# A decoder layer on one core: the time ahead of step 0 written out by engine, a second bank for one projection, five stages of codes, zeros in eight loads, sums of equal indices in one pass

## The chip, the core and the metric

The kernel runs on one core of a Trainium2 chip. The metric is the device time of one execution in microseconds (us). Three executions of the kernel before took 456.59, 458.99 and 460.17 us, median 458.99 us.

## The reference

Three sublayers, each with a residual and a layer norm. Everything is float32. The part that the change touches is the first sublayer and the preparation of the third.

```python
def attn(x, codes, scales, biases):               # x: 4 x 256 x 256, 16 heads of 128
    q = x @ (wq_codes * repeat(wq_scales, 32)) + bq        # 256 x 2048; k and v alike
    scores = einsum('bqhd,bkhd->bhqk', q, k) / sqrt(128)
    out = einsum('bhqk,bkhd->bqhd', softmax(scores), v).reshape(B, S, 2048)
    return out @ (wo_codes * repeat(wo_scales, 32)) + bo
x = layernorm(x + attn(x, ...))
x = layernorm(x + int8_expert(x, fside, ctx))     # two quantised products for each batch row
# third: a matrix of 8 experts, changed at 2048 drawn places (mask_idx), some of them drawn twice or more
deltas = softmax(expert_atom_weights) @ atoms               # 8 x 2048
weighted = deltas * sigmoid(importance)
out = xt @ W.T + segment_sum(xg * (routing weights of weighted), rows)
x = layernorm(x + ...)
```

## The kernel before

Each engine has a program of its own, written out by hand, with semaphores between them. The attention runs in 64 steps, one for each head of each batch row, numbered n from 0. Two heads share a unit, and the weights of two heads are prepared in groups of four (q, k, v, o), numbered c: SyncE (SP) loads codes and scales of group c into stage `c % STAGES`, VectorE multiplies them (`make`), ScalarE writes the high part (`high`), GpSimd or VectorE writes the rest (`lower`), and TensorE takes each product of float32 as three products of high and low parts (`three`, lines 658 to 660).

A step n of TensorE is: turn the probabilities of head n (`turn_probs`, L717), project q and k of head n + 3 (`project_qk`), project v (`project_v`), the output product of head n - 1 (`project_out`), the scores of head n + 2 (`scores`) and the weighted sum of head n (`weigh`). Between these lie six slots, `tail(PER * n + i)` with `PER = 6`, in which the other two sublayers and the preparation of the third are placed by tables of slot numbers. So slot s belongs to step s // 6.

Before step 0 the loop runs three steps from `FIRST = -3`, in which only some of these pieces exist. `project_qk` of head 1 waits there until VectorE has read the bank `qk_ps` of head 0 (`qk_low`), and the first one waits for the low parts of both the q group (GpSimd) and the k group (VectorE).

Of the third sublayer, slots 15 to 48 prepare a table of 65,664 rows of eight floats in memory: SyncE zeroes it (`ZERO_AT = 12`, one load of 2,052 KB, L421), TensorE makes the deltas (`ATOMS_MM = 24`, L949, four slots of four tiles), VectorE compares indices (`same`), TensorE sums the values of equal indices (`SAME_MM = 34`, L956, four slots of four tiles, float32 products which the chip runs as two passes each), VectorE finds doubles (`earlier`, `dup`), and GpSimd adds the sums into the table in 16 scatters, one a step, from slot 51. From slot 144 the table is read back into the wide matrix `wall`.

## Time and profile before

| | us |
|---|---|
| median of three executions | 458.99 |
| profiled execution | 458.85 |
| its span, first to last instruction | 457.1 |
| TensorE busy | 421.5 (92%) |
| VectorE busy | 341.2 (75%) |
| ScalarE busy | 293.2 (64%) |
| GpSimd busy | 250.7 (55%) |
| `turn_probs` of step 0 starts | 26.95 |
| `turn_probs` of step 9 starts | 91.18 |

The profiled execution's own time is 1.75 us above its span. Times in the trace count from the first instruction. The start of `turn_probs` marks the start of a step on TensorE, and the distances between these marks can be compared between two kernels of the same order of work. The granted clock is a share of 2.4 GHz: 1.00 is 2.4 GHz and 0.50 is 1.2 GHz.

### The profile page before, as it was taken

What the parts mean: (1) busy time and instruction counts of PE and PEld (TensorE: products, weight loads), DVE (VectorE), ACT (ScalarE), POOL (GpSimd) and SP (SyncE); (2) the same over time, 40 slices, a digit from 0 to 9 for tenths busy, and PEclk for the clock granted to TensorE, in tenths of its full rate; (3) what the DMA queues carried; (4) which work ended last, traced back from release to release, by engine and by line L of the source; (5) the groups of instructions that cost most, each with busy time, mean ns of one, the idle gap of its engine ahead of it and who ended that gap; (6) DMA issues with size and microseconds to landing.
All of it is one profiled execution on the core that took longest, in us unless ns stands there. A gap on an engine that the chain in (4) does not pass through costs nothing.

```text
span 457.1 us, 9065 instructions
## 1 busy us (share of the span) xinstructions
PE 421.5 (92%) x3127; PEld 394.9 (86%) x3127; DVE 341.2 (75%) x792; ACT 293.2 (64%) x760; POOL 250.7 (55%) x326
## 2 busy tenths in 40 slices
PE   5779999899999999999999999999999987999684
PEld 2768999799999999999989999989899986787473
DVE  1376946988887876778879878799889875675766
ACT  2275534577777679987778778778769764453421
POOL 5184423499988776877445463055575432724333
PEclk9998979999999999999999999999999998999869
DMA  4517899345565666001333341026423000000011
GB/s 137 138 52 230 190 132 239 94 87 111 115 108 118 139 176 210 2 1 47 94 95 114 113 106 27 1 70 102 122 66 93 2 1 0 1 1 0 2 47 46
DMA packets 41171, 39.21 MB, mean 86 GB/s; under 512 B 7165, under 2 KB 39645, under 8 KB 40669
## 3 DMA queue, kind: packets, MB, share of 16 engines
q1 hardware_dynamic: 38120, 36.62, 33.2%
q0 software_dynamic: 2624, 1.72, 2.3%
q8 instruction: 25, 0.41, 0.4%
q10 hardware_dynamic: 380, 0.30, 0.2%
q14 instruction: 22, 0.17, 0.1%
HBM read 35.39 MB, written 3.22 MB: 84 GB/s over the span
## 4 chain that ended last, share of the span: by engine, by line
PE 59%; DVE 15%; ACT 9%; POOL 8%; issue 7%; DMA 1%; ACTq 0%; POOLq 0%; DVEq 0%
PE qk_ps L658 5%; PE qk_ps L660 4%; PE qk_ps L659 4%; PE ptp L717 4%; PE out_ps L658 3%; PE score L658 3%; PE score L659 3%; PE score L660 3%; PE o_ps L658 3%; PE o_ps L660 3%; PE o_ps L659 3%; PE out_ps L660 3%; PE out_ps L659 3%; PE v_ps L658 2%; PE v_ps L659 2%
## 5 line engine op out<-in xcount | busy, mean ns | idle before, releaser
L516 POOL TENSOR_SCALAR prob<-prob,rinv 128x256 f32<-128x256 f32 x128 | 82.2, 678 | 114.5 <-DVE rinv L1315 114.4
L503 POOL TENSOR_TENSOR w_lo<-code,w_hi 128x512 fp32r<-128x512 f32 x55 | 79.8, 1453 | 29.8 <-ACT w_hi L1060 29.5
L658 PE MATMUL qk_ps<-xt_hi,w_hi 128*128 128x256 f32 x256 | 79.4, 310 | 6.7 <-DVE qk_lo L1321 3.0
L1321 DVE SCALAR_TENSOR_TENSOR qk_lo<-qk_ps,bias,qk_hi 128x256 fp32r<-128x256 f32 x128 | 55.8, 477 | 24.7 <-ACT qk_hi L1091 24.2
L660 PE MATMUL qk_ps<-xt_hi,w_lo 128*128 128x256 f32 x256 | 73.5, 287 | 0.0
L659 PE MATMUL qk_ps<-xt_lo,w_hi 128*128 128x256 f32 x256 | 73.4, 287 | 0.0
L1099 ACT ACTIVATE o_hi<-o_ps,bias 128x256 fp32r<-128x256 f32 x64 | 30.5, 477 | 58.2 <-PE o_ps L660 58.0
L1081 ACT ACTIVATE prob<-score,negmax 128x256 f32<-128x256 f32 x128 | 59.9, 478 | 7.6 <-DVE negmax L1333 7.4
L1091 ACT ACTIVATE qk_hi<-qk_ps,bias 128x256 fp32r<-128x256 f32 x128 | 54.0, 477 | 14.9 <-PE qk_ps L660 14.7
L658 PEld LDWEIGHTS qk_ps<-xt_hi,w_hi 128*128 128x128 f32 x256 | 49.8, 194 | 8.3 <-DVE qk_lo L1321 4.0
L1333 DVE TENSOR_REDUCE negmax<-score 128x2 f32<-128x512 f32 x64 | 43.6, 682 | 10.6 <-PE score L660 10.0
L659 PEld LDWEIGHTS qk_ps<-xt_lo,w_hi 128*128 128x128 f32 x256 | 50.1, 196 | 0.0
L660 PEld LDWEIGHTS qk_ps<-xt_hi,w_lo 128*128 128x128 f32 x256 | 49.9, 195 | 0.0
L1311 DVE TENSOR_TENSOR pt_lo<-ptp,pt_hi 128x512 fp32r<-128x512 f32 x64 | 44.0, 687 | 3.0 <-ACT pt_hi L1074 1.0
L1060 ACT CAST w_hi<-code 128x512 fp32r<-128x512 f32 x56 | 35.0, 629 | 15.9 <-DVE code L1296 11.5
L658 PE MATMUL out_ps<-w_hi,o_hi 128*128 128x256 f32 x128 | 39.9, 312 | 3.9 <-DVE o_lo L1328 3.9
L1328 DVE SCALAR_TENSOR_TENSOR o_lo<-o_ps,bias,o_hi 128x256 fp32r<-128x256 f32 x64 | 30.7, 479 | 15.3 <-ACT o_hi L1099 15.0
L717 PE MATMUL ptp<-ident,prob 128*128 128x128 f32 x256 | 39.0, 275 | 2.4 <-POOL prob L516 2.3
L1074 ACT CAST pt_hi<-ptp 128x512 fp32r<-128x512 f32 x64 | 37.7, 588 | 2.6 <-PE ptp L717 2.5
L658 PE MATMUL score<-qk_hi 128*128 128x256 f32 x128 | 37.8, 295 | 0.0
L658 PE MATMUL v_ps<-w_hi,xt_hi 128*128 128x256 f32 x128 | 37.6, 294 | 0.0
L1296 DVE TENSOR_TENSOR code<-code,scal 128x512 f32<-128x512 f32 x40 | 33.2, 831 | 4.8 <-DMA scal<-in_L_attn_wo_scales 3.8
(302 smaller groups left out, 1288.2 us busy)
## 6 DMA issues: line engine op xcount, KB each, us to landing
code<-in_L_attn_wq_codes SPq DMA_DIRECT2D x14, 256.0 KB, 2.6
code<-in_L_attn_wv_codes SPq DMA_DIRECT2D x14, 256.0 KB, 2.6
code<-in_L_attn_wo_codes SPq DMA_DIRECT2D x14, 256.0 KB, 2.8
scal<-in_L_attn_wo_scales SPq DMA_DIRECT2D x56, 64.0 KB, 2.5
scal<-in_L_attn_wq_scales SPq DMA_DIRECT2D x52, 64.0 KB, 3.6
code<-in_L_attn_wk_codes SPq DMA_DIRECT2D x13, 256.0 KB, 2.7
scal<-in_L_attn_wk_scales SPq DMA_DIRECT2D x52, 64.0 KB, 3.7
scal<-in_L_attn_wv_scales SPq DMA_DIRECT2D x52, 64.0 KB, 3.4
```

Source lines behind the costliest of these rows:

```text
L503: pool.tensor_tensor(weights(c, w_lo_sb), code[c % STAGES][:, :], weights(c, w_hi_sb).bitcast(F32), ALU.subtract).then_inc(w_lo["pool"], 1)
L516: pool.tensor_scalar(prob[n % 2][:, q, :], prob[n % 2][:, q, :], rinv[n % 2][:, q:q + 1], 1.0, ALU.mult, ALU.mult).then_inc(prob_made, 1)
L658: pe.matmul(dst, lh, rh, start=start, stop=False)
L659: pe.matmul(dst, lh, rl, start=False, stop=False)
L660: return pe.matmul(dst, ll, rh, start=False, stop=stop)
L717: last = pe.transpose(ptp[:, k, q * P:(q + 1) * P], prob[n % 2][:, q, k * P:(k + 1) * P], ident[:, :])
L1074: act.copy(flat(pt_hi), flat(ptp)).then_inc(pt_high, 1)
L1081: last = act.activation(prob[n % 2][:, q, :], score[:, q, :], ACT.Exp, bias=negmax[n % 2][:, q:q + 1], accum_out=rowsum[n % 2][:, q:q + 1])
L1091: act.activation(qk_hi[n % 2][:, m, :], qk_ps[:, m, :], ACT.Identity, bias=bias[:, at:at + 1]).then_inc(qk_high, 1)
L1311: dve.tensor_tensor(flat(pt_lo), flat(ptp), flat(pt_hi).bitcast(F32), ALU.subtract).then_inc(pt_low, 1)
L1321: dve.scalar_tensor_tensor(qk_lo[n % 2][:, m, :], qk_ps[:, m, :], bias[:, at:at + 1], qk_hi[n % 2][:, m, :].bitcast(F32), ALU.add, ALU.sub ...
L1333: dve.tensor_reduce(negmax[n % 2][:, :], score[:, :, :], AX.X, ALU.max, negate=True).then_inc(max_made, 1)
```

## The change

The loop no longer starts at -3. What lies ahead of step 0 is written out for each engine in an order of its own. TensorE gets eleven transposes of the identity whose result nobody reads (`keep_busy`), six ahead of the first transposes of x and five behind them. The q and k projection of head 1 goes into the bank `ptp` (`qk_bank`), and x of batch row 1 is turned in the bank `link`. Each projection waits only for its own group's low part.

`STAGES` is 5, and only the first three groups (`BLOCKED`) take their scales through TensorE. Loads of codes are placed three steps ahead of their `make` where they were two. The table's zeros go in eight loads of 513 floats a partition, five slots apart from slot 8. The deltas and the sums each take eight slots of two tiles. The sums of equal indices are now products of the one-pass kind (`same` and `halves` are `F32R`): the right-hand side has the high and low halves side by side, 16 columns, and VectorE makes the halves and adds the two results. Later slots move: `SCATTER_AT` 51 to 57, `RAW_AT` 144 to 150, `WALL_AT` 157 to 161, the loads of x for batch rows 2 and 3 to slots 54 and 66, those of the later sublayers' weights from slot 24 to 60. `tanh_t` shares the memory of `row`.

```diff
-STAGES = 3
+STAGES = 5
+BLOCKED = 3
-FIRST = -3
-    return FIRST - 1 if c < 3 else max(c - 5, -1) if c < 8 else c - 6 if c < 32 else c if c < 44 else c + 4
+    return -1 if c < 6 else c - 5 if c < 8 else c - 6 if c < 32 else c if c < 44 else c + 4
-    return "dve" if c == 1 else "pool"
+    return "dve" if c in (1, 5) else "pool"
-IDX_TURN, MIX_TURN, ATOMS_MM, SAME_MM = 15, 20, 24, 34
-ZERO_AT, FFN_IN = 12, 24
+IDX_TURN, MIX_TURN, ATOMS_MM, SAME_MM = 15, 20, 24, 36
+ZERO_AT, ZERO_BY, FFN_IN = 8, 5, 60
+X_IN = {2: 54, 3: 66}
-SCATTER_AT = 51
-RAW_AT = 144
-WALL_AT = 157
+SCATTER_AT = 57
+RAW_AT = 150
+WALL_AT = 161
+        halves = tenant(1, "halves", [P, NS_TILES, 2 * EXPERTS], F32R)
+        tanh_t = row
+        def qk_bank(n):
+            return ptp if n == 1 else qk_ps
...
-                        if max(prep_step(c) - 2, FIRST) == n:
+                        if max(prep_step(c) - 3, 0) == n:
                             load_group(sp, c)
+                for e in range(EXPERTS):
+                    if s == ZERO_AT + ZERO_BY * e:
+                        if e == 0:
+                            sp.wait_ge(zeros_made, 1)
+                        sp.dma_start(table.rearrange("(p a) e -> p (a e)", p=P)
+                                     .rearrange("p (e a) -> p e a", e=EXPERTS)[:, e, :], zeros[:, :]).then_inc(zeroed, 16)
...
             def turn_x(b, bank):
                 pe.wait_ge(x_in[b % 2], 16 * (b // 2 + 1))
+                if b == 1:
+                    wait_made(pe, 0)
...
+                if n % 2 == 0 and FIRST_UNIT[l] == u:
+                    wait_low(pe, 4 * l + m)
                 if m == 0:
-                    if n % 2 == 0 and FIRST_UNIT[l] == u:
-                        wait_low(pe, 4 * l)
-                        wait_low(pe, 4 * l + 1)
-                    if n:
+                    if n == 2:
+                        pe.wait_ge(qk_low, 2)
+                    elif n > 2:
                         pe.wait_ge(qk_low, 2 * n)
...
+                        for t in range(2 * part8, 2 * part8 + 2):
+                            last = pe.matmul(link_ps[:, 2 * t * EXPERTS:2 * (t + 1) * EXPERTS], same[:, t, :],
+                                             halves[:, t, :], start=True, stop=True)
...
+            def keep_busy(times):
+                for _ in range(times):
+                    pe.transpose(flat(v_ps)[:, 0:P], ident[:, :], ident[:, :])
             pe.wait_ge(consts, 2)
+            keep_busy(6)
             turn_x(0, flat(score))
+            keep_busy(5)
...
+            for n in range(2):
+                for m in range(2):
+                    project_qk(n, m)
+            scores(0)
+            turn_x(1, link_ps)
+            project_v(0, 0)
+            project_v(0, 1)
+            scores(1)
+            for m in range(2):
+                project_qk(2, m)
+            for n in range(STEPS + 1):
...
+                if s == ATOMS_MM + 10:
+                    dve.wait_ge(deltas_made, 8)
+                    then(dve.tensor_tensor(scaled[:, :], link_ps[:, 0:P], gates[:, :], ALU.mult))
+                    whole = scaled[:, :].rearrange("p (t e) -> p t e", e=EXPERTS)
+                    then(dve.tensor_copy(halves[:, :, 0:EXPERTS], whole))
+                    dve.tensor_tensor(halves[:, :, EXPERTS:], whole, halves[:, :, 0:EXPERTS].bitcast(F32),
+                                      ALU.subtract).then_inc(scaled_made, 1)
```

On TensorE at the first projection, before (the rows are the instructions in program order; `waits` names the semaphores ahead of one):

```order
L1011 MATMUL link<-block_rows,blocks 128x512 [waits blocks_in,blocks_made]
L1011 MATMUL out_ps<-block_rows,blocks 128x512 x2
L1013 MATMUL o_ps<-ident,brow 128x48 [waits b_in]
L658 MATMUL qk_ps<-xt_hi,w_hi 128x256 [waits w_lo_by_dve,xt_low,w_lo_by_pool,consts]
L659 MATMUL qk_ps<-xt_lo,w_hi 128x256
L660 MATMUL qk_ps<-xt_hi,w_lo 128x256
L658 MATMUL qk_ps<-xt_hi,w_hi 128x256
L659 MATMUL qk_ps<-xt_lo,w_hi 128x256
L660 MATMUL qk_ps<-xt_hi,w_lo 128x256
```

and now:

```order
L1036 MATMUL link<-block_rows,blocks 128x512 [waits blocks_in,blocks_made]
L1036 MATMUL out_ps<-block_rows,blocks 128x512
L1038 MATMUL o_ps<-ident,brow 128x48 [waits b_in]
L1040 MATMUL out_ps<-block_rows,blocks 128x512 [waits consts]
L671 MATMUL qk_ps<-xt_hi,w_hi 128x256 [waits xt_low,w_lo_by_pool]
L672 MATMUL qk_ps<-xt_lo,w_hi 128x256
L673 MATMUL qk_ps<-xt_hi,w_lo 128x256
L671 MATMUL qk_ps<-xt_hi,w_hi 128x256
L672 MATMUL qk_ps<-xt_lo,w_hi 128x256
L673 MATMUL qk_ps<-xt_hi,w_lo 128x256
L671 MATMUL qk_ps<-xt_hi,w_hi 128x256 [waits w_lo_by_dve]
L672 MATMUL qk_ps<-xt_lo,w_hi 128x256
```

The first projection's q half no longer waits for VectorE's low part of the k group, the third block product lies behind the bias, and the fillers stand ahead of these rows.

On TensorE at the border between head 0's and head 1's q and k projections, before:

```order
L659 MATMUL qk_ps<-xt_lo,w_hi 128x256
L660 MATMUL qk_ps<-xt_hi,w_lo 128x256
L658 MATMUL qk_ps<-xt_hi,w_hi 128x256 [waits qk_low]
L659 MATMUL qk_ps<-xt_lo,w_hi 128x256
L660 MATMUL qk_ps<-xt_hi,w_lo 128x256
L658 MATMUL qk_ps<-xt_hi,w_hi 128x256
```

and now:

```order
L672 MATMUL qk_ps<-xt_lo,w_hi 128x256
L673 MATMUL qk_ps<-xt_hi,w_lo 128x256
L671 MATMUL ptp<-xt_hi,w_hi 128x256
L672 MATMUL ptp<-xt_lo,w_hi 128x256
L673 MATMUL ptp<-xt_hi,w_lo 128x256
L671 MATMUL ptp<-xt_hi,w_hi 128x256
```

The wait on `qk_low` between the two heads is gone, because head 1 writes another bank.

On VectorE in steps 7 and 8, from `pt_lo` of step 7 on, before:

```order
L1311 TENSOR_TENSOR pt_lo<-ptp,pt_hi 128x512 [waits pt_high]
L1520 TENSOR_REDUCE dup<-earlier 128x8
L1315 RECIPROCAL rinv<-rowsum 128x2 [waits exp_made,dve_step]
L1296 TENSOR_TENSOR code<-code,scal 128x512 [waits w_in1]
L1516 TENSOR_TENSOR earlier<-same,before 128x1024 [waits masks]
L1321 SCALAR_TENSOR_TENSOR qk_lo<-qk_ps,bias,qk_hi 128x256 [waits qk_high,dve_step]
L1321 SCALAR_TENSOR_TENSOR qk_lo<-qk_ps,bias,qk_hi 128x256 [waits qk_high]
L1520 TENSOR_REDUCE dup<-earlier 128x8
L1337 TENSOR_TENSOR v_lo<-v_ps,v_hi 128x512 [waits v_high,dve_step]
L1333 TENSOR_REDUCE negmax<-score 128x2 [waits score_made]
L1328 SCALAR_TENSOR_TENSOR o_lo<-o_ps,bias,o_hi 128x256 [waits o_high]
L1311 TENSOR_TENSOR pt_lo<-ptp,pt_hi 128x512 [waits pt_high]
```

and now:

```order
L1355 TENSOR_TENSOR pt_lo<-ptp,pt_hi 128x512 [waits pt_high]
L1568 TENSOR_TENSOR earlier<-same,before 128x1024 [waits masks]
L1359 RECIPROCAL rinv<-rowsum 128x2 [waits exp_made,dve_step]
L1340 TENSOR_TENSOR code<-code,scal 128x512 [waits w_in3]
L1572 TENSOR_REDUCE dup<-earlier 128x8
L1365 SCALAR_TENSOR_TENSOR qk_lo<-qk_ps,bias,qk_hi 128x256 [waits qk_high,dve_step]
L1365 SCALAR_TENSOR_TENSOR qk_lo<-qk_ps,bias,qk_hi 128x256 [waits qk_high]
L1560 COPY scaled<-link 128x128 [waits sums_made]
L1561 TENSOR_TENSOR summed<-link,scaled 128x128 [waits dve_step]
L1568 TENSOR_TENSOR earlier<-same,before 128x1024 [waits masks]
L1381 TENSOR_TENSOR v_lo<-v_ps,v_hi 128x512 [waits v_high,dve_step]
L1377 TENSOR_REDUCE negmax<-score 128x2 [waits score_made]
```

The sums of equal indices, which were read in step 6, are read in step 7, and both `earlier` and one `dup` now stand in step 7, the second `dup` in step 8.

## Rows read from the trace of the kernel before

**Rows 1.** Busy time by stretch: busy us (instructions) by engine, then granted clock, DMA share, GB/s

```profile
35.20:38.60 3.40, 3.40 (x14) 2.60 (x12) 1.96 (x4) 1.94 (x4) 0.04 (x1) 0.50 0.61 176
59.10:65.90 6.80, 6.80 (x33) 6.55 (x32) 2.99 (x3) 0.26 (x1) 1.22 (x1) 0.50 1.07 129
65.90:85.37 19.47, 17.73 (x151) 17.53 (x149) 14.32 (x26) 11.05 (x30) 7.20 (x9) 1.00 0.80 191
91.18:200.00 108.82, 108.82 (x914) 108.44 (x915) 85.53 (x173) 86.55 (x221) 90.58 (x90) 1.00 0.49 112
```

**Rows 2.** Timeline of TensorE: start of steps 0, 1, 2, 4, 7, 8 and 9

```profile
26.95 0.27 PE L717 MATMUL ptp<-ident,prob 128*128 128x128 f32 x1
...
31.58 0.33 PE L717 MATMUL ptp<-ident,prob 128*128 128x128 f32 x1
...
40.90 0.27 PE L717 MATMUL ptp<-ident,prob 128*128 128x128 f32 x1
...
53.19 0.27 PE L717 MATMUL ptp<-ident,prob 128*128 128x128 f32 x1
...
78.72 0.27 PE L717 MATMUL ptp<-ident,prob 128*128 128x128 f32 x1
...
85.37 0.33 PE L717 MATMUL ptp<-ident,prob 128*128 128x128 f32 x1 [1.74 <-POOL prob L516]
...
91.18 0.33 PE L717 MATMUL ptp<-ident,prob 128*128 128x128 f32 x1 [0.36 <-POOL prob L516]
```

**Rows 3.** Waits of TensorE from 0 to 110 us: total, times, longest

```profile
PE qk_ps L658 <- DVE qk_lo L1321: 1.9, 1, 1.9
PE qk_ps L658 <- POOL w_lo L503: 1.8, 1, 1.8
```

**Rows 4.** Timeline of the opening: start, duration, instruction, idle before it

```profile
3.93 1.09 PE L667 MATMUL score<-ident,xb 128*128 128x128 f32 x4 [3.93 <-DMA xb<-in_x]
...
5.99 1.19 PE L1011 MATMUL link<-block_rows,blocks 4*128 4x512 f32 x1 [0.97 <-DMA block_rows<-in_L_attn_wk_scales]
...
7.83 3.62 PE L1011 MATMUL out_ps<-block_rows,blocks 4*128 4x512 f32 x4
...
12.16 0.55 PE L658 MATMUL qk_ps<-xt_hi,w_hi 128*128 128x256 f32 x1 [0.45 <-DVE w_lo L1301]
...
15.10 0.84 ACT L1091 ACTIVATE qk_hi<-qk_ps,bias 128x256 fp32r<-128x256 f32 x2 [1.88 <-PE qk_ps L660]
...
18.86 0.41 PE L660 MATMUL qk_ps<-xt_hi,w_lo 128*128 128x256 f32 x1
...
19.07 0.41 PE L658 MATMUL qk_ps<-xt_hi,w_hi 128*128 128x256 f32 x1
...
21.73 0.28 PE L659 MATMUL score<-qk_lo,qk_hi 128*128 128x256 f32 x1
...
21.85 0.28 PE L660 MATMUL score<-qk_hi,qk_lo 128*128 128x256 f32 x1
```

**Rows 5.** Timeline of VectorE from 71 to 82 us

```profile
71.81 0.69 DVE L1296 TENSOR_TENSOR code<-code,scal 128x512 f32<-128x512 f32 x1 [3.80 <-DMA scal<-in_L_attn_wo_scales]
...
77.90 1.94 DVE L1516 TENSOR_TENSOR earlier<-same,before 128x1024 f32<-128x1024 f32 x1
...
81.47 1.21 DVE L1520 TENSOR_REDUCE dup<-earlier 128x8 f32<-128x1024 f32 x1
```

**Rows 6.** Timeline of TensorE: one slot of deltas, one of sums, and what follows

```profile
55.61 1.06 PE L949 MATMUL link<-mix_t,atoms_imp 64*128 64x8 f32 x8
56.60 0.39 PE L658 MATMUL qk_ps<-xt_hi,w_hi 128*128 128x256 f32 x1
...
68.97 0.95 PE L956 MATMUL link<-scaled,same 128*128 128x8 f32 x8
69.78 0.36 PE L658 MATMUL score<-qk_hi 128*128 128x256 f32 x1
```

**Rows 7.** DMA issues from 35 to 90 us: times, KB each, us from issue to landing

```profile
table<-zeros SPq DMA_DIRECT2D x1, 2052.0 KB, 19.5
```

More of the change, by code:

```diff
@@ L73, in groups_at @@
 def groups_at(n):
-    return [c for c in range(3, NG) if prep_step(c) == n]
+    return [c for c in range(6, NG) if prep_step(c) == n]
 def lowered_by(c):
-    return "dve" if c == 1 else "pool"
+    return "dve" if c in (1, 5) else "pool"
 def count_by(who, c):
@@ L628, in _ @@
             lower(2)
-            for n in range(FIRST, STEPS + 1):
+            lower(3)
+            normalise(0)
+            lower(4)
+            normalise(1)
+            for n in range(STEPS + 1):
                 for c in range(8, NG):
@@ L1014, in _ @@
             pe.wait_ge(consts, CONSTS)
-            for n in range(FIRST, STEPS + 1):
-                if n == -1:
-                    turn_x(1, flat(ptp))
-                if 0 <= n < STEPS:
+            pe.matmul(first_banks[2], blocks, block_rows[:, 2, :], start=True, stop=True).then_inc(spread_first, 1)
+            for n in range(2):
[8 more added lines that the diff above has]
+                project_qk(2, m)
+            for n in range(STEPS + 1):
+                if n < STEPS:
                     turn_probs(n)
+                if n == 0:
+                    project_v(1, 0)
                 tail(PER * n)
@@ L1026, in _ @@
                 tail(PER * n + 2)
-                if 0 <= n + 2 < STEPS:
+                if 0 < n and n + 2 < STEPS:
                     project_v((n + 2) // 2, n % 2)
@@ L1251, in _ @@
             high(2)
-            for n in range(FIRST, STEPS + 1):
-                if n == -1:
-                    high_x(1, flat(ptp))
-                if 0 <= n < STEPS:
+            high_qk(0)
+            high_qk(1)
+            high(3)
+            exponentials(0)
+            high_x(1, link_ps[:, :])
+            high(4)
+            high_v(0)
+            exponentials(1)
+            high_qk(2)
+            high(5)
+            for n in range(STEPS + 1):
+                if n < STEPS:
                     high_probs(n)
                 tail(PER * n)
-                if 0 <= n + 1 < STEPS:
+                if 2 <= n + 1 < STEPS:
                     exponentials(n + 1)
@@ L1270, in _ @@
                 tail(PER * n + 5)
[L1271 removed]
+                if n < STEPS:
                     high_o(n)
@@ L1515, in tail @@
                         dve.wait_ge(masks, 3)
-                        then(dve.tensor_tensor(earlier[:, tiles, :], same[:, tiles, :],
+                        then(dve.tensor_tensor(earlier[:, tiles, :], same[:, tiles, :].bitcast(F32),
                                                before[:, :].unsqueeze(1).broadcast_to([P, 8, P]), ALU.mult))
@@ L1606, in _ @@
             dve.wait_ge(bias_ready, 1)
-            for n in range(FIRST, STEPS + 1):
-                if n == -1:
-                    low_x(1, flat(ptp))
-                if 0 <= n < STEPS:
+            low_qk(0)
+            make(3)
+            maxima(0)
+            low_qk(1)
+            inverse_sums(0)
+            make(4)
+            low_x(1, link_ps[:, :])
+            maxima(1)
+            low_v(0)
+            inverse_sums(1)
+            make(5)
+            low_qk(2)
+            lower(5)
+            for n in range(STEPS + 1):
+                if n < STEPS:
                     low_probs(n)
                 tail(PER * n)
-                if 0 <= n + 1 < STEPS:
+                if 2 <= n + 1 < STEPS:
                     inverse_sums(n + 1)
```

98 lines of the change are left out of this document (45 added, 53 removed).

## The prediction

> **What bounds the kernel now.** I read the busy times by stretch first. From 91.18 to 200 us TensorE is busy for all of 108.82 us at the granted clock 1.00 [rows 1]. It runs 914 instructions there, a step has 36 products and 4 transposes, so this is 22.9 steps of 4.75 us. VectorE needs 85.5 us for them, 3.7 us a step. In this regime TensorE sets the time and everything the change does ahead of it is moved one for one to the end. So the question is when step 9 starts, which is 91.18 us now.
>
> Then I read the starts of the steps [rows 2]. Step 0 starts at 26.95 us. If each of the nine steps up to 91.18 cost 4.75 us, they would take 42.8 us; they take 64.2. The excess of 21.4 us lies above all in step 1 (9.3 us) and in steps 4 to 6 (25.5 us). Two stretches run at the granted clock 0.50, which is 1.2 GHz: 3.4 us from 35.20 and 6.8 us from 59.10 [rows 1]. In the opening the products of 256 columns start 0.21 us apart at 18.86 and 0.12 us apart at 21.73 [rows 4]: until about 21.5 us TensorE is at 1.2 GHz too, although no record of the throttle says so. The waits name the rest: 1.9 us on the low part of q and k of head 0, 1.8 us on GpSimd's low weights in step 1, 1.7 us ahead of step 8 [rows 2, 3]. On VectorE the wait of 3.8 us for scales at 71.81 [rows 5] lies behind the transfer of zeros, which took 19.5 us to land [rows 7].
>
> **The change part by part.**
>
> *Opening to step 0.* The five fillers behind the transposes of x: four such transposes cost 1.09 us [rows 4], so five cost 1.35 us, and the block products start at 6.4 instead of 5.99 us. The six passes of the block products take 5.46 us to the end of the last (5.99 to 11.45), so with the bias TensorE is free at 11.8 us, the last pass draining beside what follows. The first projection starts at 11.9 instead of 12.16 us, as it needs only the q group. Twelve products at 0.21 us let ScalarE read it at 14.65 instead of 15.10 us. The projection of head 1 no longer waits 1.9 us for the bank: it ends at 17.0, and the scores of head 0 start their last product at 18.2 instead of 21.85 us. From there to step 0 it was 5.1 us [rows 2, 4]; now it holds the maxima, the exponentials, the copy of x of row 1, its low part and twelve products, by the durations of the same pieces 5.2 us. Step 0 starts at 23.4. In step 0 TensorE then waits some 1 us for the low part of head 2, which I put at 5.2 us against 4.6 before. **Step 1 starts at 28.6 instead of 31.58, a gain of 3.0 us.** The six fillers ahead of x lie in the 3.93 us that TensorE waits for x and cost nothing; without that cover they would cost 1.6 us. Bounds: 1 us (loads of groups 3 and 4, now in flight beside codes 1 and 2, delay the first groups) to 6.5 us (the clock, below).
>
> *Step 1.* With five stages group 4 and 5 are loaded ahead of step 0, so the wait of 1.8 us for their low parts goes, and with it the stretch at 0.50, which followed that idle time directly and cost half of 3.4 us. 9.3 us become 5.8 (4.75 and 1.0 for adding x by a float32 product): **a gain of 3.5 us**, between 1.8 (the clock falls all the same) and 3.6. Late next is the low part of head 3 on VectorE, which I have in the 5.8.
>
> *Steps 2 and 3* keep their work and took 12.3 us for 12.2 of work: no gain.
>
> *Steps 4 to 6.* A slot of deltas costs 0.99 us [rows 6]; four of them stood between single projections of 0.72 us, and the clock fell at 59.10. The same passes in eight half slots cost the same 3.9 us, but between two half slots lies as much other work as before between whole ones. Between sums (0.81 us a slot, also beside 0.72 us) the clock stayed at 1.00 [rows 1, 6], and the new mix has a smaller share of small products than that. I take it that the clock stays up: 3.4 us. The sums go from 32 passes of 0.10 us to 16; I price a pass of 16 columns at the same 0.10 us, so 1.6 us instead of 3.2 (bounds 1.0 and 3.2: a pass costs as much as a weight load and not less). Step 4 then takes 4.75 + 2.95 = 7.7, step 5 4.75 + 1.0 = 5.7, step 6 with six of eight half slots 4.75 + 1.2 = 5.95 us, together 19.4. They took 25.5 us. **Gain 6.1 us.**
>
> *Steps 7 and 8.* Here VectorE becomes the bound. It had 12.5 us for them (78.72 to 91.18) and was late from the wait for scales on. That wait goes, since zeros now come in eight pieces of 256 KB behind which a load waits little. But one `earlier` (1.94 us [rows 5]) moves from step 6 into step 7, and the read of the sums (two small operations, 0.6 us with a hop) with it. VectorE's work in steps 7 and 8 is 2 x 3.7, two `earlier` (1.9 and 1.2), two `dup` (1.21 each), 0.6 for the sums and 0.7 for the places: 13.8 us for 9.9 us of TensorE's work. It enters step 7 in time but leaves step 8 with its `low_qk` 0.4 us late, so 14.2 us. **Loss 1.7 us**; between a gain of 2.6 (VectorE's slack takes it all) and a loss of 2.5.
>
> *Rest.* Scatters, the read of the table and `wall` shift by a step or less in a stretch where TensorE never waits: nothing. If the cover goes, a late table is a wait on ScalarE, in the rival below. The other moved loads (x of rows 2 and 3, the later weights) are asked for over 50 us after they land.
>
> **Sum:** 3.0 + 3.5 + 6.1 - 1.7 = 10.9 us. Step 9 starts at 80.3 instead of 91.18. The profiled execution took 458.85 us, close to the median of 458.99, so the forecast is **447.9 us**.
>
> A rule of the skill speaks against one part. The trace shows TensorE busy from 5.99 to 11.4 us with products of four rows while it stayed at 1.2 GHz [rows 4], and it shows no stretch of transposes alone. The Trainium skill (TensorE: Matmul & The Clock Gate, Part 4: PE-mode transpose) says that transposes don't count as busy for the clock gate. By that the eleven fillers raise nothing and cost 0.4 us, which is the sum above, 447.9; if they count, it would be the first rival's 444.4.
>
> **The rivals.**
>
> *The fillers raise the clock early.* For it: the fillers and the transposes of x fill 1.6 to 6.4 us with one gap of 0.7. Against: the block products right behind left the clock at 1.2 GHz before. The block products would end at 8.6, the first projection start at 10.3 with its low weights (1.6 us earlier), take 1.4 instead of 2.6 (1.1), and the scores follow 0.8 sooner: 3.5 us more, **444.4 us**.
>
> *The clock falls again in steps 4 and 5* at the small products. It needs the half slots to act as the whole ones did. Price as before, 3.4 us: **451.3 us**. The pile-up on VectorE at its upper bound, or an opening that gains 1 us, give 449 to 450.
>
> *Slower: the clock stays at 1.2 GHz far into the steps.* The written-out opening leaves TensorE small gaps (1 us in step 0, some in the first projections), and the rise at 21.5 us came only at the end of 4.5 us of products without a gap. While it is low, a step costs 9.5 us instead of 4.75. It outweighs the gain of 10.9 once it lasts some 22 us past 18 us, to 40 us; at 50 us it gives **464 us**. Against it: from 11.9 us on TensorE has over 6 us of products in a row, more than it had before.
>
> *No change.* The loads ahead saturate the transfers (zeros, indices and groups together), VectorE waits for scales in each step, and steps 1 to 8 keep their excess; only the opening gains 3 us: **456 us**. Against it: twelve groups of 0.5 MB, 2.1 MB of zeros and 1.5 MB of indices and atoms over the 55 us from 23 to 78 are 175 GB/s, and the stretch to 85.37 us ran at 191 [rows 1].
>
> **How the numbers follow.** Forecast 0.57, fillers 0.18, clock falls or a larger pile-up 0.15, no change 0.05, slower 0.05. The range of 443.5 to 452.5 takes in the first three cases with the bounds of single terms. Under 1% (4.6 us) this kernel's three times can't be told apart. Faster by over 1% is below 454.4: 0.9; within 0.06; slower 0.04.
>
> **What would show it.** In the new profile: the second projection writes `ptp` with no wait ahead; `turn_probs` of steps 1, 2, 4, 7 and 9 at 28.6, 34.4, 46.6, 66.0 and 80.3 us; no granted clock of 0.50 between 20 and 80 us; no wait of VectorE on scales; VectorE without idle time in steps 7 and 8 while TensorE waits there some 4 us; and from step 9 to the end 365.9 us as before. It is wrong if the clock falls, if step 7 doesn't pile up, or if the tail behind 200 us, whose chains I take as untouched, moves.

## The result

| | before | after |
|---|---|---|
| median of four executions each, us | 459.38 | 452.26 |
| lowest and highest, us | 456.59, 460.17 | 451.80, 454.07 |
| profiled execution, us | 458.85 | 452.58 |
| its span, us | 457.1 | 450.8 |
| `turn_probs` of step 9, us | 91.18 | 80.56 |
| `turn_probs` of step 10, us | 95.98 | 88.58 |

The ratio of after to before is 0.986, with an interval of 0.9819 to 0.9900. The kernel is faster by 1.4%, and the span is 6.3 us shorter. The forecast was 447.9 us, 11 us of gain. The direction held and 4 to 5 us of the gain are missing.

I lay the marks of the steps beside those of before. The first table is worked out from the starts of `turn_probs`. Each row is a stretch between two marks.

| stretch | before, us | after, us | gain | forecast |
|---|---|---|---|---|
| start to step 1 | 31.58 | 27.72 | 3.86 | 3.0 |
| step 1 | 9.32 | 5.89 | 3.43 | 3.5 |
| steps 2 and 3 | 12.29 | 12.29 | 0 | 0 |
| steps 4 to 6 | 25.53 | 22.03 | 3.50 | 6.1 |
| steps 7 and 8 | 12.46 | 12.63 | -0.17 | -1.7 |
| **to step 9** | 91.18 | 80.56 | **10.62** | **10.9** |
| step 9 | 4.80 | 8.02 | -3.22 | 0 |
| step 10 to the end | 361.1 | 362.2 | -1.1 | 0 |

So step 9 started almost where it was forecast, and right behind that mark 3.2 us were lost, and 1.1 us later on. These are the marks on which the table rests, from the timeline of TensorE after (start, duration, what; they answer to [rows 2]):

```profile
27.72 0.60 PE L735 MATMUL ptp<-ident,prob 128*128 128x128 f32 x4
...
33.61 0.60 PE L735 MATMUL ptp<-ident,prob 128*128 128x128 f32 x4
...
45.90 0.60 PE L735 MATMUL ptp<-ident,prob 128*128 128x128 f32 x4
...
67.93 0.60 PE L735 MATMUL ptp<-ident,prob 128*128 128x128 f32 x4
...
76.26 0.39 PE L671 MATMUL v_ps<-w_hi,xt_hi 128*128 128x256 f32 x1 [0.69 <-DVE v_lo L1381]
80.56 0.66 PE L735 MATMUL ptp<-ident,prob 128*128 128x128 f32 x4 [0.88 <-POOL prob L526]
82.70 0.36 PE L671 MATMUL qk_ps<-xt_hi,w_hi 128*128 128x256 f32 x1 [1.49 <-DVE qk_lo L1365]
88.58 0.60 PE L735 MATMUL ptp<-ident,prob 128*128 128x128 f32 x4
```

The last four rows show three waits in a row, all of them behind VectorE in the end: for a low part of v, for probabilities that GpSimd scales by VectorE's `rinv`, and for the low part of q and k.

The busy times by stretch (columns as in [rows 1]):

```profile
15.40:83.60 68.20, 62.95 (x486) 58.02 (x486) 56.86 (x110) 39.37 (x106) 31.05 (x35) 1.00 0.75 162
83.60:87.00 3.40, 3.40 (x18) 3.40 (x17) 2.35 (x6) 2.25 (x8) 2.32 (x3) 0.50 0.77 251
...
67.93:88.58 20.65, 17.41 (x127) 16.36 (x126) 18.01 (x33) 11.19 (x29) 8.96 (x10) 0.92 0.55 122
```

Both stretches at the granted clock 0.50 of [rows 1] are gone. A new one of 3.4 us stands at 83.6, 0.9 us behind the wait of 1.49 us. In steps 7 to 9 (the last row) VectorE is busy 18.01 of 20.65 us.

VectorE and GpSimd in these steps (two timelines; the first answers to [rows 5]). `rinv`, the reciprocal of the sum of a head's probabilities, is made by VectorE, and GpSimd scales the probabilities by it:

```profile
69.79 1.21 DVE L1568 TENSOR_TENSOR earlier<-same,before 128x1024 f32<-128x1024 f32 x1
...
71.71 1.21 DVE L1572 TENSOR_REDUCE dup<-earlier 128x8 f32<-128x1024 f32 x1
...
74.27 1.21 DVE L1568 TENSOR_TENSOR earlier<-same,before 128x1024 f32<-128x1024 f32 x1
...
77.71 1.21 DVE L1572 TENSOR_REDUCE dup<-earlier 128x8 f32<-128x1024 f32 x1
78.95 0.17 DVE L1359 RECIPROCAL rinv<-rowsum 128x2 f32<-128x2 f32 x1
...
80.56 1.21 DVE L1577 TENSOR_TENSOR place<-place_f,idx_f 128x16 uint32<-128x16 f32 x1
81.69 0.86 DVE L1365 SCALAR_TENSOR_TENSOR qk_lo<-qk_ps,bias,qk_hi 128x256 fp32r<-128x256 f32 x2
```

```profile
79.22 1.29 POOL L526 TENSOR_SCALAR prob<-prob,rinv 128x256 f32<-128x256 f32 x2 [5.38 <-DVE rinv L1359]
80.47 1.26 POOL L513 TENSOR_TENSOR w_lo<-code,w_hi 128x512 fp32r<-128x512 f32 x1
```

No row of VectorE from 69.18 to 85 us has idle time in front of it. Two `earlier`, two `dup` and the work on the places lie between 69.79 and 81.8. GpSimd stands idle 5.38 us for `rinv`. The last of VectorE's extra operations, 16 elements a partition, takes 1.21 us. It starts at 80.56, within GpSimd's `w_lo` of 80.47 to 81.73, and `qk_lo`, for which TensorE waits, begins when it is over. The four operations on the places together take 2.1 us (79.62 to 81.69), where the forecast had 0.7.

The opening (timeline of TensorE, answers to [rows 4]):

```profile
1.58 1.54 PE L1027 MATMUL v_ps<-ident 128*128 128x128 f32 x6 [1.58 <-POOL ident L482]
3.85 1.12 PE L683 MATMUL score<-ident,xb 128*128 128x128 f32 x4 [0.73 <-DMA xb<-in_x]
4.76 1.27 PE L1027 MATMUL v_ps<-ident 128*128 128x128 f32 x5
6.20 2.04 PE L1036 MATMUL link<-block_rows,blocks 4*128 4x512 f32 x2 [0.17 <-DMA block_rows<-in_L_attn_wk_scales]
...
15.09 0.40 PE L672 MATMUL ptp<-xt_lo,w_hi 128*128 128x256 f32 x1
15.30 0.30 PE L673 MATMUL ptp<-xt_hi,w_lo 128*128 128x256 f32 x1
15.44 0.28 PE L671 MATMUL ptp<-xt_hi,w_hi 128*128 128x256 f32 x1
15.56 0.28 PE L672 MATMUL ptp<-xt_lo,w_hi 128*128 128x256 f32 x1
```

The second projection goes into `ptp` with no wait ahead. The spacing of its products falls from 0.21 to 0.12 us at 15.4: there the clock rises to 2.4 GHz, inside the second projection, where before it rose at 21.5. That place differs from one profiled execution to the next: in the eight kernels below that keep the second bank and show one rise only there, the narrow spacing begins between 14.7 and 18.6 us, and step 1 starts between 26.95 and 28.71.

One half slot of deltas and one of sums, with what follows (timeline of TensorE, answers to [rows 6]):

```profile
55.54 0.61 PE L967 MATMUL link<-mix_t,atoms_imp 64*128 64x8 f32 x4
56.08 0.39 PE L671 MATMUL qk_ps<-xt_hi,w_hi 128*128 128x256 f32 x1
56.30 0.28 PE L672 MATMUL qk_ps<-xt_lo,w_hi 128*128 128x256 f32 x1
...
63.25 0.28 PE L974 MATMUL link<-halves,same 128*128 128x16 f32 x2
63.39 0.36 PE L671 MATMUL qk_ps<-xt_hi,w_hi 128*128 128x256 f32 x1
63.59 0.28 PE L672 MATMUL qk_ps<-xt_lo,w_hi 128*128 128x256 f32 x1
```

A half slot of deltas holds TensorE for 0.54 us. The wide products that follow stand 0.22 instead of 0.12 us apart once, and the last wide product ahead of the second half slot of this step starts 0.21 instead of 0.12 us before it (56.78 and 56.99): 0.73 us in all. A half slot of sums holds it 0.14 us and costs some 0.1 us behind it.

### The profile page after: what moved, and what is told of

It is laid out like the page before. It is cut to its first block, busy times and chain, and to the rows that moved or that the text cites. A ratio compares the mean times of both kernels' runs of the same rounds, so it can differ in the third digit from the quotient of the medians.

```text
span 450.8 us, 9064 instructions
## 1 busy us (share of the span) xinstructions
PE 419.7 (93%) x3122; PEld 391.3 (87%) x3122; DVE 343.9 (76%) x796; ACT 293.2 (65%) x760; POOL 248.1 (55%) x325
## 3 DMA queue, kind: packets, MB, share of 16 engines
HBM read 35.39 MB, written 3.22 MB: 86 GB/s over the span
## 4 chain that ended last, share of the span: by engine, by line
PE 61%; DVE 17%; ACT 9%; issue 6%; POOL 5%; DMA 1%; ACTq 0%; POOLq 0%; DVEq 0%
PE qk_ps L671 5%; PE qk_ps L673 4%; PE qk_ps L672 4%; PE ptp L735 4%; PE score L671 3%; PE score L672 3%; PE score L673 3%; PE o_ps L671 3%; PE out_ps L671 3%; PE o_ps L673 3%; PE o_ps L672 3%; DVE qk_lo L1365 3%; PE out_ps L673 3%; PE out_ps L672 3%; ACT prob L1117 2%
## 5 line engine op out<-in xcount | busy, mean ns | idle before, releaser
L526 POOL TENSOR_SCALAR prob<-prob,rinv 128x256 f32<-128x256 f32 x128 | 79.6, 642 | 113.2 <-DVE rinv L1359 113.2
L513 POOL TENSOR_TENSOR w_lo<-code,w_hi 128x512 fp32r<-128x512 f32 x54 | 78.2, 1450 | 26.8 <-ACT w_hi L1096 26.6
L671 PE MATMUL qk_ps<-xt_hi,w_hi 128*128 128x256 f32 x252 | 77.9, 309 | 3.9 <-DVE qk_lo L1365 3.4
L673 PE MATMUL qk_ps<-xt_hi,w_lo 128*128 128x256 f32 x252 | 72.0, 286 | 0.0
L672 PE MATMUL qk_ps<-xt_lo,w_hi 128*128 128x256 f32 x252 | 71.9, 285 | 0.0
L671 PEld LDWEIGHTS qk_ps<-xt_hi,w_hi 128*128 128x128 f32 x252 | 48.6, 193 | 7.3 <-DVE qk_lo L1365 3.2
L672 PEld LDWEIGHTS qk_ps<-xt_lo,w_hi 128*128 128x128 f32 x252 | 48.9, 194 | 0.0
L673 PEld LDWEIGHTS qk_ps<-xt_hi,w_lo 128*128 128x128 f32 x252 | 48.7, 193 | 0.0
L671 PE MATMUL o_ps<-pt_hi,v_hi 128*128 128x256 f32 x128 | 36.6, 286 | 0.0
```

The costliest lines, as they stand in the source:

```text
L513: pool.tensor_tensor(weights(c, w_lo_sb), code[c % STAGES][:, :], weights(c, w_hi_sb).bitcast(F32), ALU.subtract).then_inc(w_lo["pool"], 1)
L526: pool.tensor_scalar(prob[n % 2][:, q, :], prob[n % 2][:, q, :], rinv[n % 2][:, q:q + 1], 1.0, ALU.mult, ALU.mult).then_inc(prob_made, 1)
L671: pe.matmul(dst, lh, rh, start=start, stop=False)
L672: pe.matmul(dst, lh, rl, start=False, stop=False)
L673: return pe.matmul(dst, ll, rh, start=False, stop=stop)
```

## The experiments

Ten kernels ran, in three groups, each group on one chip. Seven executions of the kernel before ran beside each of the first two groups and eighteen beside the third, and each ratio is against those. "After" is the changed kernel, and its steps are those of its one profiled execution. The four questions are: what takes steps 7 to 9 so long, what each part of the opening brings, what cut slots cost, and which of three edits keeps VectorE from waiting for scales.

### The pile-up on VectorE

```diff
-                for half, at in ((0, SAME_MM + 6), (1, SAME_MM + 10)):
+                for half, at, dup_at in ((0, 32, 38), (1, 44, 50)):
...
-                    if s == at + 2:
+                    if s == dup_at:
...
-                if s == SAME_MM + 14:
+                if s == 56:
```

> The changed kernel with VectorE's search for doubles taken apart: first earlier in slot 32 (step 5), first dup in 38 (step 6), second earlier in 44 (step 7), second dup in 50 (step 8), places in 56 (step 9); the reads of the sums stay in step 7. Theory (the pile-up on VectorE in steps 7 and 8 delays TensorE, and the idle time behind it brings the clock to 1.2 GHz in step 9): steps 7 to 9 take 14.6 to 15.5 us instead of 20.65, no granted clock of 0.50 near 84 us, and the time falls by 5 to 6 us to about 446.5. Rival (VectorE is late there for another reason, such as sharing memory with GpSimd or transfers): the steps stay over 18 us and the gain is under 2 us.

Measured: 446.10 us (445.16 to 447.57, four executions), ratio 0.9744 (0.9709 to 0.9778). Steps 7 to 9 took 15.12 us, after 20.65. From the timeline of VectorE, the busy times by stretch, and the mark of step 10:

```profile
80.04 0.17 DVE L1577 TENSOR_TENSOR place<-place_f,idx_f 128x16 uint32<-128x16 f32 x1
```

```profile
66.15:81.27 15.12, 14.93 (x127) 14.73 (x126) 13.71 (x30) 11.06 (x29) 7.62 (x9) 1.00 0.59 131
```

The same 127 instructions of TensorE now take 14.93 us of 15.12, at the clock 1.00, and VectorE has 13.71 us of work beside them instead of 18.01. The operation on the places takes 0.17 us where no GpSimd operation lies beside it. The theory stands: with the work taken apart, 5.5 us of steps 7 to 9 are gone, and the fall of the clock with them. The experiment doesn't part two things: it takes work away from VectorE in these steps, and it moves the operation on the places out of GpSimd's `w_lo`, which by itself takes 1.04 us off VectorE, right ahead of the operation that TensorE waited for in step 9. So sharing the memory with GpSimd, which was the rival, had a part in the pile-up. Outside these steps, 1.8 us come from an earlier step 0, 20.95 instead of 22.73, of which below, and 1.8 us were given back in steps 13 to 16, where TensorE waited 1.1 us for probabilities that GpSimd scaled behind its scatters.

The same, with both `earlier` and the scatters earlier still:

```diff
-                for half, at in ((0, SAME_MM + 6), (1, SAME_MM + 10)):
+                for half, at, dup_at in ((0, 32, 36), (1, 38, 44)):
...
-                if s == SAME_MM + 14:
+                if s == 50:
...
-SCATTER_AT = 57
-RAW_AT = 150
-WALL_AT = 161
+SCATTER_AT = 51
+RAW_AT = 144
+WALL_AT = 157
```

> The search for doubles earlier still: earlier in slots 32 and 38, dup in 36 and 44, places in 50, so that steps 5 and 6, which the deltas and sums lengthen on TensorE, carry it; scatters, read of the table and wall then go back to slots 51, 144 and 157 as before the change. Theory: steps 7 to 9 take 14.6 to 15.0 us, and steps 32 and 33, which take 11.9 us in the changed kernel and 11.15 before, take 11.15 again: 0.8 us less than the first experiment, about 445.3, or 2.9% less than before. Rival (the longer steps 32 and 33 come from something else): they stay at 11.9 and the time is that of the first experiment, 446.

Measured: 446.44 us (445.17 to 447.46), ratio 0.9721 (0.9688 to 0.9754). The span was 443.4 us, the shortest of all. From the start of step 0 to the start of step 63, which leaves the opening and the end out, it took 341.8 us, the first kernel 343.7 and after 347.7. In its timeline TensorE waits for nothing from step 7 to step 9, and `turn_probs` stand at 67.78, 73.03, 77.77 and 82.76. It also settles the loss behind step 30, for which after's and its own timeline of TensorE show the wait ahead of `turn_probs` of step 34:

```profile
201.78 0.66 PE L735 MATMUL ptp<-ident,prob 128*128 128x128 f32 x4
206.77 0.63 PE L835 MATMUL out_ps<-ident,s_t 128*128 128x128 f32 x4 [0.61 <-ACT x L1189]
208.67 0.60 PE L735 MATMUL ptp<-ident,prob 128*128 128x128 f32 x4
```

```profile
195.82 0.60 PE L735 MATMUL ptp<-ident,prob 128*128 128x128 f32 x4
200.34 0.63 PE L835 MATMUL out_ps<-ident,s_t 128*128 128x128 f32 x4 [0.20 <-ACT x L1189]
202.23 0.60 PE L735 MATMUL ptp<-ident,prob 128*128 128x128 f32 x4
```

With the table's later slots as before, step 32 takes 4.75 and step 33 6.41 us, as in the kernel before, and not 5.02 and 6.89. So the 0.76 us lost there came from moving the scatters, the read of the table and `wall` by a step or less; which of the three wasn't tried. The 0.8 us that this was forecast to bring against the first kernel can't be seen in the medians.

### The opening

The eleven fillers left out:

```diff
-            keep_busy(6)
...
-            keep_busy(5)
```

> The changed kernel without the eleven filler transposes. Theory (the fillers did nothing for the clock; it rose at 15.7 us because the second projection no longer waits): the products of the first projection still start at half speed 0.21 us apart, the clock rises between 15 and 18 us, step 1 starts within 0.5 us of 27.7 and the time moves by less than 1 us. Rival (the fillers brought the rise forward): the rise comes over 2 us later and step 1 starts 1 to 3 us later.

Measured: 450.67 us (449.94 to 451.61), ratio 0.9847 (0.9815 to 0.9878). The spacing falls to 0.12 us at 15.8, as in after, and step 0 starts at 21.97 instead of 22.73. Steps 7 and 8 take as long as in after, but the clock doesn't fall at 84 us and step 9 takes 6.54 instead of 8.02 us:

```profile
79.80 0.65 PE L735 MATMUL ptp<-ident,prob 128*128 128x128 f32 x4 [0.90 <-POOL prob L526]
...
86.34 0.60 PE L735 MATMUL ptp<-ident,prob 128*128 128x128 f32 x4
```

The difference of 1.48 us is what that fall costs. It is less than half of the 3.4 us, since products stand 0.21 us apart at the low clock and 0.12 at the high one.

The fillers left out of the best kernel (the two edits above together):

> The kernel with the search for doubles earlier and the old slots of the tail, without the eleven fillers. In the first experiment the clock was at full speed from 5.6 to 9.0 us, behind the fillers, which the first run of the changed kernel did not show. Theory (the fillers raise the clock in some executions and lower the time by up to 2 us there, depending on when they meet the throttle): this one is 0 to 1.5 us slower than with them, step 1 at 26.9 to 27.9 us. Rival (they only delay the block products by 0.2 us): equal within 0.5 us or a little faster.

Measured: 446.94 us (445.45 to 447.33), ratio 0.9715 (0.9679 to 0.9751), the same as with fillers. On average they bring nothing that can be measured here. In single executions something else was seen once. These are the busy times by stretch of the profiled execution of the first kernel above, with fillers:

```profile
0.00:5.50 5.50, 3.39 (x15) 2.92 (x15) 0.08 (x1) 1.87 (x2) 4.43 (x19) 1.00 0.55 149
5.50:8.90 3.40, 3.37 (x9) 1.09 (x7) 1.99 (x3) 0.62 (x1) 0.77 (x7) 1.00 1.10 257
8.90:15.70 6.80, 5.99 (x28) 6.00 (x29) 2.76 (x5) 2.70 (x8) 2.03 (x2) 0.50 1.12 247
```

There the first record of the clock, at 5.5 us, is 1.00, right behind 15 transposes and with nothing else done on TensorE before. Ahead of it there is no record, and the 1.00 in the first row is no reading. The block products took half their usual time (1.12 instead of 2.04 us for two). At 8.9 us the clock fell for 6.8 us, and all in all step 0 started 1.8 us earlier. In the other eight profiled executions with fillers full clock is first seen between 14.7 and 21.4 us (21.4 in the kernel with one bank, at most 18.6 in the others), in the two without them at 15.9 and 17.4. The Trainium skill (TensorE: Matmul & The Clock Gate, Part 4: PE-mode transpose) says that a transpose doesn't count as busy in the way a product does. In the eight traces the products of four rows behind the transposes run at half speed, which agrees with it; in the one above they run at full speed with nothing but transposes before them, and there the measurement counts.

The second bank left out:

```diff
         def qk_bank(n):
-            return ptp if n == 1 else qk_ps
+            return qk_ps
...
-                    if n == 2:
-                        pe.wait_ge(qk_low, 2)
-                    elif n > 2:
+                    if n:
                         pe.wait_ge(qk_low, 2 * n)
```

> The changed kernel with head 1's q and k projection in the bank qk_ps again, so that it waits until VectorE has read head 0's. Theory (the second bank moves the clock's rise forward, since the products then come without a gap): the wait of 1.9 us ahead of head 1's projection returns, the clock rises 2 to 6 us later than 15.7, and step 1 starts at 30 to 32 us instead of 27.7, which costs 2.5 to 4 us in all. Rival (the wait is covered by the chain to the probabilities): step 1 starts within 1 us of 27.7.

Measured: 454.66 us (453.02 to 455.54), ratio 0.9881 (0.9842 to 0.9921). From its timeline of TensorE:

```profile
16.73 0.58 PE L671 MATMUL qk_ps<-xt_hi,w_hi 128*128 128x256 f32 x1 [1.92 <-DVE qk_lo L1362]
...
21.41 0.37 PE L671 MATMUL v_ps<-w_hi,xt_hi 128*128 128x256 f32 x1
21.61 0.28 PE L672 MATMUL v_ps<-w_lo,xt_hi 128*128 128x256 f32 x1
21.73 0.28 PE L673 MATMUL v_ps<-w_hi,xt_lo 128*128 128x256 f32 x1
```

The wait of 1.9 us is back, products stay 0.21 us apart until 21.6, and step 1 starts at 30.69 instead of 27.72, 3.0 us later. Against the eight other kernels with the bank whose clock rose once, of 26.95 to 28.71, it is 2.0 to 3.7 us. So what these traces show is about the wait of 1.9 us. What lies above that goes with where the clock rises, which differs by itself from one trace to the next (14.7 to 18.6 us with the bank, 21.6 without). That the bank moves the rise forward fits them all, and one trace without the bank doesn't show by how much.

### Whole slots against half slots

```diff
-                    if s == ATOMS_MM + part8:
+                    if part8 < 4 and s == ATOMS_MM + part8:
...
-                        for t in range(2 * part8, 2 * part8 + 2):
+                        for t in range(4 * part8, 4 * part8 + 4):
```

> The changed kernel with the deltas in four whole slots of four tiles, as before. Theory (the whole slots brought the clock down, the half slots saved it, but a cut costs 0.2 us a slot): without a fall of the clock steps 4 and 5 would take 14.2 us instead of 15.3; with the fall, which I expect, 17.0 to 17.5, and the time is 2 us more. Rival (the fall at 59 us was luck of its phase and not due to the whole slots): no granted clock of 0.50 in steps 4 and 5 and 1 us less.

Measured: 450.92 us (449.91 to 454.33), ratio 0.9856 (0.9800 to 0.9912), so on the whole the same as after. Inside it, the two steps with the deltas take 12.40 and 4.81 us, 17.21 in all; after 15.33. From its timeline of TensorE and the busy times by stretch:

```profile
50.55 1.05 PE L967 MATMUL link<-mix_t,atoms_imp 64*128 64x8 f32 x8
...
52.83 1.87 PE L967 MATMUL link<-mix_t,atoms_imp 64*128 64x8 f32 x8
```

```profile
51.90:58.70 6.80, 6.80 (x33) 6.55 (x32) 3.24 (x4) 0.11 (x1) 1.28 (x1) 0.50 1.12 160
```

The clock falls at 51.9, in front of the fourth slot. The whole slots themselves are cheaper: four at some 1.18 us are 4.7, eight half slots at 0.73 are 5.8. With two steps of 4.75 us, 17.21 leaves 3.0 us for the clock. Cutting the slots buys 3.0 us of clock for 1.1 us of switches, and 17.21 less 15.33 is the 1.9 us that remain. The clock fell at the whole slots in both kernels that have them, the kernel before and this one, and in none of the ten profiled kernels with half slots did it fall in steps 4 and 5. The 2 us that the expectation put on the whole time weren't seen. At the end it came out even, since the later steps 7 to 9 had no fall of the clock at 84 us here (step 9 took 6.53 us).

### Stages, zeros, and the lead of the loads

Each of the first two edits of this group undoes one part alone:

```diff
-STAGES = 5
+STAGES = 3
```

> The changed kernel with three stages of codes instead of five; the loads are still placed three steps ahead but wait for the group three before. Theory of the prediction (five stages take the waits for scales and for the low weights in step 1 away): VectorE waits 1 to 4 us for scales in steps 0 to 8, TensorE waits for low weights in step 1, and the time is 2 to 4 us more. Rival (the order of the opening and the eight loads of zeros do it alone): within 0.5 us of the changed kernel.

Measured: 450.97 us (449.19 to 454.26), ratio 0.9857 (0.9801 to 0.9914). Step 1 took 5.89 us, exactly as in after, and VectorE had no wait for scales up to 95 us. Five stages alone bought nothing, and step 1's wait on GpSimd's weights is gone without them.

```diff
-                for e in range(EXPERTS):
-                    if s == ZERO_AT + ZERO_BY * e:
...
+                if s == 12:
+                    sp.wait_ge(zeros_made, 1)
+                    sp.dma_start(table.rearrange("(p a) e -> p (a e)", p=P).rearrange("p (e a) -> p e a", e=EXPERTS),
+                                 zeros[:, :].unsqueeze(1).broadcast_to([P, EXPERTS, TABLE_ROWS // P]))\
+                      .then_inc(zeroed, 16)
```

> The changed kernel with the table's zeros in one load of 2 MB in slot 12, as before. Theory (the eight small loads are what took VectorE's wait for scales away): the one load takes some 15 to 20 us to land, the loads of codes behind it land late, and VectorE waits 1 to 4 us for scales in steps 3 to 7; TensorE is late by 0 to 3 us at step 7. Rival (placing the loads three steps ahead covers a slow transfer too): no wait for scales, steps as in the changed kernel, and the time within 1 us of it.

Measured: 450.80 us (449.79 to 452.38), ratio 0.9801 (0.9765 to 0.9836). The zeros took 23.9 us to land in one load, a median of 8.2 us each in eight, and still nothing waited. With both edits undone:

> The changed kernel with both of the edits undone that were each worth nothing alone: three stages of codes instead of five, and the zeros of the table in one load instead of eight. The loads stay three steps ahead. Theory (the placement three steps ahead is what took VectorE's wait of 3.80 us for scales away, and stages or pieces are only a second cover): no wait of VectorE for scales over 0.5 us from 30 to 95 us, steps 4 to 9 as in the changed kernel, 450 to 452.5 us. Rival (with three stages a load can't start before its stage is free, so that three steps ahead is not had; each edit alone covers for the other): with both undone the wait of 2 to 4 us on VectorE is back near step 6, the pile-up behind it grows, and the time is 453 to 456 us.

Measured: 453.21 us (449.69 to 455.50, nine executions), ratio 0.9887 (0.9847 to 0.9927). Then also the lead of the loads:

```diff
-                        if max(prep_step(c) - 3, 0) == n:
+                        if max(prep_step(c) - 2, 0) == n:
```

> As the kernel before in this call (three stages, zeros in one load), and the loads of codes and scales placed two steps ahead of their multiplication, as in the kernel before the change. Theory (the placement decides): VectorE waits 2 to 4 us for scales at one place between 55 and 80 us, while the zeros are in flight, and the time is 452 to 456 us. Rival (the wait of the kernel before came from where the other loads stood, the later sublayers' weights from slot 24 on, which the change moved to slot 60, behind the zeros): no such wait here either, and 450 to 452.5 us.

Measured: 459.42 us (456.78 to 462.19, ten executions), ratio 1.0036 (1.0013 to 1.0059), no faster than the kernel before. From the timelines of VectorE of the two:

```profile
69.03 0.69 DVE L1337 SCALAR_TENSOR_TENSOR code<-code,scal 128x512 f32<-128x512 f32 x1 [4.59 <-DMA scal<-in_L_attn_wq_scales]
```

```profile
65.55 0.69 DVE L1339 TENSOR_TENSOR code<-code,scal 128x512 f32<-128x512 f32 x1 [7.87 <-DMA scal<-in_L_attn_wo_scales]
```

and of TensorE of the second:

```profile
68.70 0.60 PE L973 MATMUL link<-halves,same 128*128 128x16 f32 x2 [6.55 <-DVE halves L1554]
```

Each of the two edits is a cover for the other: one alone undone costs nothing, both undone bring back a wait of 4.59 us. From step 0 to step 10 it took 66.8 us, against 64.3 with three stages alone, so 2.4 us of the wait reached TensorE; neither has a fall of the clock at 84 us. The rival of that run was right, its 2 to 4 us a little low, and the median lies at the lower end of its range. In the ratios, 0.9887 against 0.9857 and 0.9801 with one edit undone, the loss isn't clear of the noise beside three stages; the wait and the steps show it. The scales waited for were asked for right behind the zeros, in both kernels with a wait, and took a median of 18.6 and 18.0 us to land. What five stages change with the zeros in one load can be seen too: SyncE asks for them at 36.67 us there, and at 45.01 with three stages. With the lead at two steps as well the wait is 7.87 us, and now TensorE stands 6.55 us for the halves, since VectorE makes them behind its wait. Step 6 took 15.98 us instead of 6.70. The clock fell for 10.2 us at 65.3. The theory had the place and the sign, and its 452 to 456 us were too low, since it counted VectorE's wait and neither the halves behind it nor the clock. With the other two undone the third step of lead is worth 6.2 us by the medians. What it is worth beside five stages and eight loads wasn't tried.

## Why the prediction was off

**The opening** had the right parts, and its gain was forecast 0.9 us too small. That the bank removes a wait of 1.9 us is shown by its experiment. What I priced too low was the clock: I had the products stay 0.21 us apart up to 18.2 us, and in this execution they did so up to 15.4, inside the second projection. As that place lies between 14.7 and 18.6 us in the kernels with the bank, part of the 0.9 us is the luck of this execution: with the rise at 18.6, the kernel with one load of zeros started step 1 at 28.71, where the forecast had 28.6. The first projection was not faster either: it started at 12.15 instead of the forecast 11.9, and ScalarE read it at 15.11, forecast 14.65. Step 1 takes 5.89 us, forecast 5.8. The reason I gave for that, "with five stages", fell: with three it is the same. What else in the order written out ahead of step 0 removed the wait, the groups loaded there or the low part of group 5 on VectorE, wasn't separated.

**Steps 4 to 6**: that the clock stays up held; the 3.4 us put on it measured 3.0. The term that failed is "The same passes in eight half slots cost the same 3.9 us". They cost 5.8, as each switch between wide and small products costs 0.2 us more, which the 0.99 us of a whole slot had left out as well. Steps 4 and 5 took 15.33 us against a forecast of 13.4. The sums were priced well, 0.24 us for a half slot against 0.2; the 0.38 us of waiting in step 6 for the halves was a hop on VectorE that I had not put on the path, and the cast ahead of it took 1.30 us beside GpSimd's `w_lo`. Together 2.6 us of the missing gain.

**Steps 7 and 8**: the pile-up is there, VectorE has no idle time, and TensorE waits. I priced it at 14.2 us for two steps; it took 12.63, and two steps were the wrong stretch. The sum in it was wrong as well: 7.4, 1.9, 1.2, 2.4, 0.6 and 0.7 are 14.2 and not 13.8, so with the 0.4 us of delay it would have been 14.6. The step that failed is "It enters step 7 in time but leaves step 8 with its `low_qk` 0.4 us late" together with "from step 9 to the end 365.9 us as before". VectorE left step 8 with the work on the places still to do, 2.1 us where I had 0.7, and TensorE waited 1.49 us in step 9. Steps 7 to 9 lasted 20.65 us where the forecast's 14.2 and 4.8 make 19.0. The 1.6 us between them are the clock's fall at 83.6 (1.48 us, by the kernel without fillers), plus rounding. Without the fall the three steps would have been close to the forecast, but by two misses of opposite sign: 1.6 us less than forecast in steps 7 and 8, and 1.7 more in step 9, which took 6.54 us without the fall. The fall itself was not in the sum. The forecast said that no granted clock of 0.50 would be seen between 20 and 80 us, which held; the fall came at 83.6, outside the window I had named. It followed idle time, as the stretch of before in step 1 did; but three kernels with the same steps 7 and 8 had idle time there and no fall, so idle time alone doesn't settle it.

**The rest**: 365.9 us from step 9 to the end became 370.2. Besides step 9 itself there are 0.33 us in step 22, 0.27 in step 32 and 0.49 in step 33. "Nothing" was wrong for the last two, by the experiment with the slots of before. The one in step 22 was gone there too (step 22 takes 4.75 us in several of the kernels), but no row names its cause.

**Scales**: "that wait goes, since zeros now come in eight pieces" named one of three covers. The lead of three steps is enough with either of the other two, and isn't when both are undone. The expectations for the kernels with three stages and with one load were better than the prediction's own reasons, which took the pieces as the cause for one wait and the stages as the cause for the other.

**The sum.** 0.9 us better in the opening, 0.1 worse in step 1, 2.6 worse in steps 4 to 6, 1.5 better in steps 7 and 8, 3.2 worse in step 9, 1.1 worse behind it: 10.9 less 4.6 is 6.3 us. That is the difference of the two spans, 457.1 and 450.8. The rival "larger pile-up" stood at 449 to 450 us. It was nearer than the forecast, and its mechanism was seen, a step later than it said. The rival "clock falls again", 451.3 us, was nearer still, and that is luck: it had the fall in steps 4 and 5, where none came.

**Better than both** are the three versions with `earlier` and `dup` apart and earlier. Their medians, 446.10, 446.44 and 446.94 us, can't be told apart; the one with the table's later slots as before and with the fillers has the shortest span and lies 12.7 us under the 459.15 us of the kernel before beside it.

## What to carry over

When work is moved toward an engine that has little slack, add up its work over every step in which it lies or spills, not up to the next mark: here two steps looked settled and the third paid 3.2 us. Cut small products into more slots only for a reason that the clock gives, since each switch between small and wide ones costs, 0.2 us here. Undo redundant covers together as well as one by one: two edits that were worth nothing alone hid a wait of 4.6 us between them.

## What the runs showed of the hardware

A small operation of VectorE from memory to memory took many times its length beside GpSimd's `w_lo`: 128x16 elements took 1.21 us in one kernel (80.56, `w_lo` from 80.47 on) and 0.17 us in another, where nothing lay beside them. `halves<-scaled`, 128x128, took 1.30 us beside a `w_lo` that began 0.06 us earlier. The ends of these operations look like a wait for the end of `w_lo` and not like slower work. The operation on the places began inside a `w_lo` in eight kernels and ended 0.02 to 0.04 us behind its end in each; the cast of `halves` began inside one in all eleven kernels that have it, and ended 0.07 to 0.09 us behind its end. An operation of which one input lies in a bank was not held up: `summed`, 128x128, in the kernel with the spread work, beside a `w_lo` from 70.91 to 72.19, took the 0.29 us that it takes alone:

```profile
71.37 0.29 DVE L1561 TENSOR_TENSOR summed<-link,scaled 128x128 f32<-128x128 f32 x1
```

In the same kernel a `code` of 0.67 us took 2.69 us beside a scatter, a `w_lo` and the scaling of probabilities on GpSimd:

```profile
97.78 2.69 DVE L1340 TENSOR_TENSOR code<-code,scal 128x512 f32<-128x512 f32 x1
```

The Trainium skill (GPSIMD Engine Reference, 1. Specifications) says that GpSimd shares its interfaces to the memory with VectorE, and that there is contention with VectorE's instructions that have two inputs there or run in a two-port mode. The operation on the places, `code` and `summed` agree with it, the first two with both inputs in the memory and the third with one. The cast of `halves` has one input, and no row shows the mode that it ran in.

The clock fell close behind idle time or among small products of TensorE or such of few rows: at 83.6 behind a wait of 1.49 us, at 51.9 between slots of eight passes, at 65.3 inside a wait of 6.55 us, and in the kernel with the spread work at 8.9 at the end of the products of four rows. Whether it falls isn't settled by the order of work that these traces show. Of the kernels that kept the slots of steps 7 to 9, after and those with one load of zeros, with one bank and with the lead of two steps had the fall in step 9. Those without fillers, with whole slots and with three stages, whose step 8 was just as long, had none and took 6.5 us for step 9. Executions of one kernel differ in it too: the mean granted clock of the four of the kernel with the spread work was 0.975, 0.979, 0.990 and 0.990.
